# Pairs of blocks from block 9 instead of 5, weight differences in single blocks, y's addition ahead of the maxima

### What does this kernel compute?

```python
x = L0_attn_x                      # (4, 8192, 1024) float32
# layer 0: linear recurrence over time with 64 states
u = einsum('bld,nd->bln', layernorm(x), W_in)
h[t] = h[t-1] * Abar + u[t] * Bbar
x = x + einsum('bln,dn->bld', h * C_param, W_out)
# feed-forward, 1024 -> 4096 -> 1024, both weights ternary
def bitlinear(x, w):               # activations: round(x * 127 / max|x| of the row)
    return quant_act(x) @ quant_weight(w).T
x = x + bitlinear(gelu(bitlinear(layernorm(x), w1)), w2)
```

### What does the change do?

Pairs begin at block 9 (12 pairs of 33 blocks where there were 14; 11 where there were 13 on the odd cores), so blocks 5 to 8 become single ones. The twelve `wdiff` are put three to a block in blocks 4 to 6 (one group stays in block 2), and the four `wdiff3` go between the maxima of block 8. `mix` is split into `addy` and `requant`; in pairs `addy` of block c0+2 stands ahead of most maxima of the pair. Block 2 is rounded on VectorE (`hquant`) instead of ScalarE (`k2round`). The blocks' front (statistics, recurrence, y, rounding) of block c0+2 of pair 0 is made before the pairs. GpSimd's list is stretched in the same way (left out below, with the matching conditions on ScalarE).

```diff
@@ -25,7 +25,7 @@
 VE_TILES = (0, 4)
-PAIR0 = 5
+PAIR0 = 9
...
@@ -261,21 +261,31 @@
             load(7)
             txn(6)
             tk1(4)
+            load(8)
             tk2(3)
-            load(8)
             tk1(5)
-            txn(7)
-            tk1(6)
-            tk2(4)
+            for b in range(4, 7):
+                txn(b + 3)
+                load(b + 5)
+                tk1(b + 2)
+                tk2(b)
+            txn(10)
+            load(12)
+            tk1(9)
+            tk2(7)
+            txn(11)
+            txn(12)
+            load(13)
+            tk1(10)
+            tk2(8)
             for q in range(pairs(own)):
                 c0, c1 = PAIR0 + 2 * q, PAIR0 + 2 * q + 1
-                if q == 0:
-                    load(9)
-                    load(10)
+                if q > 0:
+                    load(c0 + 4)
+                    if c1 + 2 < own:
+                        txn(c1 + 2)
                 else:
-                    load(c0 + 4)
-                if c1 + 2 < own:
-                    txn(c1 + 2)
+                    load(c1 + 4)
                 if c0 + 4 < own:
                     txn(c0 + 4)
                 if c0 + 2 < own:
...
@@ -541,7 +557,6 @@
             for gi in range(4, 8):
                 gelu(2, gi)
             hbf(4)
-            k2round(2)
             for gi in range(4):
                 gelu(3, gi)
             xnorm(6)
@@ -552,12 +567,24 @@
             gelu(3, 7)
             k2round(3)
             hbf(6)
-            for gi in range(4):
-                gelu(4, gi)
-            xnorm(7)
+            for b in range(4, 8):
+                for gi in range(4):
+                    gelu(b, gi)
+                xnorm(b + 3)
+                for gi in range(4, 8):
+                    gelu(b, gi)
+                hbf(b + 3)
+                k2round(b)
+            xnorm(11)
+            gelu(8, 0)
+            gelu(8, 1)
+            gelu(8, 2)
+            hbf(11)
+            gelu(8, 3)
+            xnorm(12)
             for gi in range(4, 8):
-                gelu(4, gi)
-            k2round(4)
+                gelu(8, gi)
+            k2round(8)
 
...
@@ -720,19 +747,25 @@
                 D_().then_inc(S["scan"], 1)
 
             def mix(c):
+                addy(c)
+                requant(c)
+
+            def addy(c):
                 v.wait_ge(S["y"], c + 1)
+                v.tensor_tensor(x_of(c), xb_of(c), py, ALU.add)
+                D_().then_inc(S["x2"], 1)
+
+            def requant(c):
                 xx = x_of(c)
                 xc, k1h, k1b = (xce, k1he, k1be[c]) if c < 2 else (xcs, k1s[c % 2], k1s[c % 2])
-                if c >= PAIR0 + 2:
-                    v.wait_ge(S["M4"], 4 * ((c - PAIR0) // 2))
-                v.tensor_tensor(xx, xb_of(c), py, ALU.add)
-                D_().then_inc(S["x2"], 1)
                 v.bn_stats(st3[:, 0, :], xx[:, 0:512])
                 v.bn_stats(st3[:, 1, :], xx[:, 512:1024]); D_()
                 v.bn_aggr(mv2, st3); D_()
                 if c >= 1:
                     v.wait_ge(S["inv2"], c)
                 v.tensor_scalar(ve2, mv2[:, 1:2], EPS, None, op0=ALU.add).then_inc(S["ve2"], 1)
+                if c > PAIR0 + 2:
+                    v.wait_ge(S["M4"], 4 * ((c - PAIR0) // 2))
                 v.tensor_scalar(xc, xx, mv2[:, 0:1], None, op0=ALU.subtract); D_()
                 v.tensor_reduce(amx, xc, AX.X, ALU.max, apply_absolute_value=True); D_()
                 v.wait_ge(S["inv2"], c + 1)
@@ -775,13 +808,15 @@
                 else:
                     v.tensor_copy(a2_of(c, n), f)
                 D_()
-                if c < 2:
+                if c < 3:
                     v.tensor_scalar(q, r, 127.0, None, op0=ALU.mult); D_()
                 else:
                     v.tensor_scalar(q, r, 127.0, None, op0=ALU.mult).then_inc(S["hs"], n)
 
             def hquant(c):
                 hscale(c)
+                if c == 2:
+                    v.wait_ge(S["hT0"], 16)
                 v.tensor_scalar(k2h[c % 2], h_of(c), two(sc2, c), MAGIC, op0=ALU.mult, op1=ALU.add)
                 D_().then_inc(S["k2h"], 1)
                 v.tensor_scalar(k2b[c % 2], k2h[c % 2], -MAGIC, None,
...
@@ -931,38 +966,57 @@
             hmax(2, 2)
             wdiff(0, 2)
             hmax(2, 3)
-            hscale(2)
+            hquant(2)
             scan(4)
             fin(1)
             stats(6)
-            wdiff(1, 0)
             hmax(3, 0)
-            wdiff(1, 1)
             hmax(3, 1)
             scan(5)
             mix(4)
             hmax(3, 2)
             hmax(3, 3)
             hscale(3)
-            wdiff(1, 2)
-            wdiff(2, 0)
-            wdiff(2, 1)
             mix(5)
             scan(6)
-            fin(2)
-            stats(7)
-            wdiff(2, 2)
-            hmax(4, 0)
-            wdiff(3, 0)
-            hmax(4, 1)
-            wdiff(3, 1)
-            mix(6)
-            hmax(4, 2)
-            wdiff(3, 2)
-            hmax(4, 3)
-            hscale(4)
-            for j in range(4):
-                wdiff3(j)
+            for b in range(4, 7):
+                fin(b - 2)
+                stats(b + 3)
+                hmax(b, 0)
+                wdiff(b - 3, 0)
+                hmax(b, 1)
+                wdiff(b - 3, 1)
+                addy(b + 2)
+                hmax(b, 2)
+                hmax(b, 3)
+                hscale(b)
+                scan(b + 3)
+                requant(b + 2)
+                wdiff(b - 3, 2)
+            fin(5)
+            stats(10)
+            hmax(7, 0)
+            hmax(7, 1)
+            mix(9)
+            hmax(7, 2)
+            hmax(7, 3)
+            hscale(7)
+            scan(10)
+            stats(11)
+            mix(10)
+            fin(6)
+            scan(11)
+            stats(12)
+            hmax(8, 0)
+            wdiff3(0)
+            hmax(8, 1)
+            wdiff3(1)
+            mix(11)
+            hmax(8, 2)
+            wdiff3(2)
+            hmax(8, 3)
+            hscale(8)
+            wdiff3(3)
             xsums(0)
             for q in range(pairs(own)):
                 c0, c1 = PAIR0 + 2 * q, PAIR0 + 2 * q + 1
@@ -976,14 +1030,14 @@
                 def add12(j):
                     addto(4 * q + j, c0, j, 1, pq[j % 2], "M3", "sn2", "a12")
 
-                fin(3 if q == 0 else c1 - 4)
+                fin(PAIR0 - 2 if q == 0 else c1 - 4)
                 add11(0)
                 add22(0)
-                if c0 + 2 < own:
+                if q > 0 and c0 + 2 < own:
                     scan(c0 + 2)
                 add11(1)
                 add12(0)
-                if c1 + 2 < own:
+                if q > 0 and c1 + 2 < own:
                     stats(c1 + 2)
                 add22(1)
                 add11(2)
@@ -999,6 +1053,8 @@
                 add22(3)
                 if c1 + 2 < own:
                     scan(c1 + 2)
+                if q > 0 and c0 + 2 < own:
+                    addy(c0 + 2)
                 hmax(c0, 1)
                 hmax(c1, 2)
                 add12(3)
@@ -1006,8 +1062,8 @@
                 hmax(c1, 3)
                 hmax(c0, 3)
                 hscale(c0, 2)
-                if c0 + 2 < own:
-                    mix(c0 + 2)
+                if q > 0 and c0 + 2 < own:
+                    requant(c0 + 2)
                 if c1 + 2 < own:
                     mix(c1 + 2)
                 if q > 0:
...
@@ -1082,14 +1138,14 @@
 
             def mm2(c, lo=0, hi=32):
                 po = pout if c < PAIR0 or c % 2 else pout2
-                period = (c - 3) // 2 if c % 2 else (c - 4) // 2
+                period = (c - PAIR0) // 2 + 1
                 bank = 3 if c < PAIR0 or c % 2 else 4
                 if lo == 0:
                     t.wait_ge(S[f"hT{c % 2}"], 16 * (c // 2 + 1))
-                    if c >= 4 and period < pairs(own):
+                    if c >= PAIR0 - 1 and period < pairs(own):
                         t.wait_ge(S["g21"], 4 * period + bank)
                         t.wait_ge(S["a12"], 4 * period + bank)
-                    elif c >= 4:
+                    elif c >= PAIR0 - 1:
                         t.wait_ge(S["out"], c - 1)
                     elif c >= 1:
                         t.wait_ge(S["out"], c)
@@ -1147,10 +1203,25 @@
             mmy(5)
             mm2(2, 16, 32)
             mmu(6)
-            mm1(4, 0, 4)
-            mmy(6)
-            mm1(4, 4, 8)
-            mm2(3)
+            for b in range(4, 7):
+                mm1(b, 0, 4)
+                mmy(b + 2)
+                mm1(b, 4, 8)
+                mmu(b + 3)
+                mm2(b - 1)
+            mm1(7, 0, 4)
+            mmy(9)
+            mm1(7, 4, 8)
+            mmu(10)
+            mm2(6, 0, 16)
+            mmy(10)
+            mm2(6, 16, 32)
+            mm1(8, 0, 2)
+            mmu(11)
+            mm1(8, 2, 6)
+            mmy(11)
+            mm1(8, 6, 8)
+            mm2(7)
 
             def prod(bank, a, w, start, sem):
```

(6 more changed lines are left out.)

### Where does the old version spend its time?

How to read it: one execution, slowest core, us unless ns; L and a number is a source line. 1 busy time by engine, 2 the same in 40 slices (tenths; PEclk the granted TensorE clock), 3 DMA queues, 4 the chain that set the end, 5 groups by cost and what they waited for, 6 DMA issues and landing times.

```text
span 1154.7 us, 14631 instructions; the slowest of 8 cores (1129.3 to 1154.7 us)
## 1 busy us (share of the span) xinstructions
PE 952.9 (83%) x4366; PEld 418.3 (36%) x4366; DVE 738.4 (64%) x1158; ACT 642.0 (56%) x608; POOL 105.1 (9%) x163
## 2 busy tenths in 40 slices
PE   0115628789595999999999999999999999999996
PEld 0102213334242444444444444444444434444442
DVE  0258886978684758575757576767676767666600
ACT  2279880452365656565656565656565656565550
POOL 1003030101000000000000000000000000000000
PEclk9999959889797999999999999999999999999998
DMA  6936724233415152526252525353434353423150
GB/s 193 332 115 263 320 72 120 64 74 92 100 19 128 19 116 68 112 71 110 74 108 76 103 81 99 85 97 84 97 85 96 83 97 85 96 69 85 44 110 36
DMA packets 213958, 120.59 MB, mean 104 GB/s; under 512 B 203184, under 2 KB 203184, under 8 KB 211824
## 3 DMA queue, kind: packets, MB, share of 16 engines
q1 hardware_dynamic: 206096, 66.08, 28.6%
q0 software_dynamic: 7776, 53.48, 12.7%
HBM read 51.38 MB, written 17.30 MB: 59 GB/s over the span
## 4 chain that ended last, share of the span: by engine, by line
PE 55%; DVE 17%; DVEq 10%; issue 7%; DMA 6%; ACT 3%; SPq 1%; ACTq 1%; POOL 0%; POOLq 0%
PE pw L1100 28%; PE pw L1157 20%; PE pr L1157 4%; DVE sm L760 4%; DMA BIG<-woutT 3%; DVEq L768 2%; DVE BIG L728 2%; DMA BIG<-w2t 2%; DVEq L704 2%; DVEq L891 1%; ACT BIG L432 1%; DVE BIG L820 1%; ACT BIG L437 1%; DVEq L720 1%; DVE sm L737 1%
## 5 line engine op out<-in xcount | busy, mean ns | idle before, releaser
L1100 PE MATMUL pw<-BIG 128*128 128x512 fp8e4 x2112 | 485.2, 391 | 21.5 <-DMA BIG<-BIG 19.7
L1157 PE MATMUL pw<-BIG 128*128 128x512 fp8e4 x1344 | 309.6, 382 | 27.6 <-DVE BIG L794 27.6
L1100 PEld LDWEIGHTS pw<-BIG 128*128 128x128 bf16 x2112 | 209.2, 100 | 288.5 <-issue 57.7
L567 ACT COPY BIG<-pw 128x512 f32<-128x512 f32 x168 | 98.0, 584 | 217.6 <-PE pw L1157 217.4
L1157 PEld LDWEIGHTS pw<-BIG 128*128 128x128 f16 x1344 | 131.1, 98 | 191.6 <-issue 38.5
L760 DVE TENSOR_REDUCE sm<-BIG 128x1 f32<-128x1024 f32 x132 | 156.0, 1210 | 12.6 <-ACT BIG L451 8.5
L532 ACT ACTIVATE BIG<-BIG,sm 128x4096 f16<-128x4096 f32 x31 | 117.6, 3794 | 59.3 <-DVE sm L781 59.3
L924 DVE TENSOR_TENSOR BIG<-pw,BIG 128x512 f32<-128x512 f32 x112 | 77.1, 689 | 104.7 <-ACT BIG L567 66.6
L571 ACT ACTIVATE BIG<-BIG,sm 128x512 f32<-128x512 f32 x168 | 119.3, 719 | 43.8 <-DVE BIG L924 43.8
L535 ACT ACTIVATE BIG<-BIG,sm 128x4096 bf16<-128x4096 f16 x31 | 115.0, 3708 | 2.9
L794 DVE SCALAR_TENSOR_TENSOR BIG<-pw,sm,BIG 128x1024 f32<-128x1024 f32 x33 | 42.3, 1283 | 89.4 <-PE pw L1100 86.4
(11 more groups left out here) (108 smaller groups left out, 685.7 us busy)
## 6 DMA issues: line engine op xcount, KB each, us to landing
out<-BIG POOLq DMA_DIRECT2D x33, 512.0 KB, 3.6
BIG<-w1t POOLq DMA_DIRECT2D x8, 2048.0 KB, 36.2
BIG<-w2t POOLq DMA_DIRECT2D x8, 2048.0 KB, 17.8
BIG<-xh SPq DMA_DIRECT2D x28, 512.0 KB, 4.4
BIG<-xh POOLq DMA_DIRECT2D x5, 512.0 KB, 5.2
BIG<-BIG SPq DMA_TRANSPOSE x95, 3.4
BIG<-winT SPq DMA_DIRECT2D x1, 256.0 KB, 27.2
BIG<-woutT SPq DMA_DIRECT2D x1, 256.0 KB, 31.0
```

Of the source, the lines that this page charges most:

```text
L567: s.copy(dst, src).then_inc(S[sem], 1)
L1100: i = t.matmul(po[:, d * 512:(d + 1) * 512], k2T[c % 2][:, m, :], t2T[m // 4][:, m % 4, d * 512:(d + 1) * 512], start=(m == 0), stop=(m == ...
L1157: m = t.matmul(bank, a[:, k, :], w[:, k, :], start=start and k == 0, stop=k == 3, skip_group_check=not start)
```

### What were the times without the change?

| | before |
|---|---|
| time, median of 3 runs (us) | 1154.92 (1152.42 to 1156.62) |
| profiled execution (us) | 1156.52 |
| its span, slowest core 0 (us) | 1154.7 |
| spans of cores 0 to 7 (us) | 1154.7, 1129.3, 1148.6, 1145.0, 1146.8, 1139.1, 1152.1, 1138.1 |
| TensorE matmul busy (us, share of span) | 952.9, 83% |
| VectorE busy | 738.4, 64% |
| ScalarE busy | 642.0, 56% |
| GpSimd busy | 105.1, 9% |

### Did it help?

New time over old: 0.9541, so faster.

| | before | after |
|---|---|---|
| time, median of 4 runs each (us) | 1155.58 (1152.42 to 1156.62) | 1103.56 (1098.98 to 1129.44) |
| ratio of the times | | 0.9541, 95% interval 0.9501 to 0.9581 |
| profiled execution (us) | 1156.52 | 1105.01 |
| its span, slowest core 0 (us) | 1154.7 | 1103.4 |
| mean granted clock of core 0 | 0.946 | 0.968 |

The change made the kernel 4.6% faster, by 52 us where 36 had been forecast. One run of the kernel after, that of 1129.44 us, had a die at a lower clock than the other; the ratio leaves it out.

A forecast was written before the change was run, and what follows sets the result against it. TensorE was taken to set the pace where the change acts. The terms, 1155 - 25.5 - 12 - 3 - 2 - 2 + 6.7, gave 1117 us; with a possibly lower clock 1119 was predicted, 1105 to 1134 in 8 of 10 cases.

The forecast's parts named there:

- y's wait goes in all pairs: TensorE's wait for the addition freeing y's bank goes in all 13 pairs that have it, 13 x 1.96 = 25.5 us.
- The step that failed: the clock: Clock 0.96 in the window without a wait, 0.99 in the other; a never-pausing TensorE may get less: 1117 became 1119.
- the clock behind a long gap that is lost: Eight matmuls after a gap take 3.57 us instead of about 1.7; a lost gap gives back some 2 us more.
- The first pair's gap shrinks: TensorE's 14.3 us gap at the first pair shrinks to some 2 us, with differences made under block 8's `mm1`: 12 less.
- The second pair's gap keeps some 10 us: At the second pair, 13.3 us becomes about 10, 3 us less: one `mix` leaves the chain, two transpositions meet.
- Block 2's rounding on VectorE: Rounding block 2 on VectorE should give 2 us, by the prediction's own estimate.
- Four single blocks for two pairs: Two pairs become four single blocks, adding 32 matmuls at 0.21 = 6.7 us on TensorE; VectorE has room under them.
- The rival in which VectorE's weight differences stall TensorE 8 us in each of these blocks: Blocks 4 to 8 stall 40 us and the clock takes back y's 25: about 1183 us; chance of slower 0.03.

### Why was the prediction right in direction and too small in size?

**The main cause.** In every pair TensorE stood 1.9 to 2.2 us waiting for VectorE to free y's bank. Behind that gap the clock fell to its lower level, on the slowest core in all 12 pairs that have 96 matmuls behind it, so that these took 22.4 to 22.6 us where they take 20.89; over the eight cores it fell behind 81 of 92 such gaps. With the addition ahead of the maxima both are gone: a pair takes 54.42 us where it took 58.04. The addition moved alone, with pairs still from block 5, brought the kernel to 1112.2 us, beside 1152.6 for the kernel before on the same chip. The whole change brought it from 1155.6 to 1103.6 us. With all of the change but this one move the kernel took 1133.4 us.

**y's wait goes in all pairs: right.** Forecast 25.5 us by the waits; the trace shows 25.6 us before and none after. The wait in the first pair, though, was worth nothing by itself: with the addition moved alone, the gap at the second pair grew from 13.29 to 15.28 us.

**The step that failed: the clock.** The prediction saw a clock of 0.96 in the window without a wait and 0.99 in the one with it, took the lower clock for the price of density, and added 2 us in case a TensorE that never pauses were granted less. It was the other way round. The window of 0.96, from 405 to 434 us, held the end of the clock's fall behind the wait that ended at 402.9 us, in the window before. In steps of 2 us (length, busy us, granted clock, DMA share, GB/s) the clock was 0.79, then 0.50, the lower level of 1.2 GHz, then 0.85, and 1.00 again from 409 us:

```profile
403.00:405.00 2.00, 2.00 (x8) 0.79 0.03 8
405.00:407.00 2.00, 2.00 (x6) 0.50 0.00 0
407.00:409.00 2.00, 2.00 (x9) 0.85 0.00 0
```

In the kernel after, TensorE is busy for all of 292 us at 1.00. The missing term is the clock lost behind y's wait. On core 0 the 12 stretches of 96 matmuls behind it took 270.3 us, where they take 12 x 20.89 = 250.7 at the full clock: 19.6 us. The same prediction knew the fall behind the long gaps of 14.3 and 13.3 us, and had only not asked whether a gap of 1.9 us does the same. It does: with an added wait of 2.3 us in ten pairs and no other change of order the kernel after went from 1103.6 to 1136.8 us, 23.3 us of waits and 12.3 us of slower matmuls on its slowest core, where the two add up to 2 us more than the core's growth of 33.5. A gap of 0.68 us does not (1111.0 us, and 20.89 us in every stretch). So where the prediction had added 2 us for the clock, the clock gave back 19.6. The 2 us that it took off for the clock behind a long gap that is lost did not come: both gaps shrank and neither went, and the eight matmuls behind them still took 3.50 and 3.57 us, beside 3.57 before. The Trainium skill, "TensorE: Matmul & The Clock Gate", section "Part 1: The HAM clock gate (the "warmup" mystery)", says that the throttled state is the default and that activity releases it; by that rule a busier TensorE has the higher clock, and the traces agree, with a mean of 0.946 before and 0.968 after on core 0.

**The first pair's gap shrinks: right.** Forecast about 2 us of 14.3, measured 3.17: with the weight differences made under the last single block's products, only the sums of the activations (from 410.74 us) and the output addition (to 413.78 us) are left behind these products. The prediction had not counted the sums.

**The second pair's gap keeps some 10 us: nearly.** It is 12.15 us. One block's rounding had gone from VectorE's chain, but the transposition of the block that is left stood in the DMA queue behind the large one of the hidden layer, and VectorE waited 8.25 us for it where it had waited 3.37. The prediction had seen that the two meet, and priced it too low.

**What was missed on the other side: a new gap of 5.54 us** in block 8, where TensorE waits for a transposed input. Its transposition is issued at 378.9 us, right behind block 7's large one (373.98 us, 4.79 us to issue). Block 2's rounding on VectorE took 2.35 + 1.23 us where ScalarE had taken 3.80 + 3.71, and cut the gap within block 3's products from 10.7 to 7.3 us, a gain of 3.4 where 2 had been put down as an estimate without a row. All waits outside y's fell by 42.4 - 31.2 = 11.2 us; the prediction had 12 + 3 + 2 = 17.

**Four single blocks for two pairs: right.** Forecast 6.7 us by the matmuls. A single block takes 28.94 us (302.40 less 273.46, the starts of two blocks' output products), two of them 57.9 against 54.42 for a pair: 3.5 us each time, 6.9 in all. The rival in which VectorE's weight differences stall TensorE 8 us in each of these blocks did not come about: from 231 to 376 us TensorE is busy without a gap.

**The account.** For core 0, in the two profiled executions: 25.6 (y's waits) + 19.6 (the clock behind them) + 11.2 (other waits) - 6.9 (single blocks) = 49.5 us of 1154.7 - 1103.4 = 51.3. Without the clock's term it would be 29.9. The clock's term is about 1 us low: from the first of the 12 stretches to the last (403.46 to 1042.76 us) eleven pairs took 639.3 us, which is 11 x 54.42 + 21.6 of waits + 19.1, where the lengthened stretches among them give 18.1.

The late start of the pairs and the spread differences are worth less than y's move, and how much depends on it. With y's move made, the profiled executions give 4.6 us: at the same stretch of blocks 11 and 12 the kernel with all of the change stands at 503.3 us and that with y's move alone at 507.9 us, and they keep this distance to the end (993.1 and 997.7); the medians, 1103.6 and 1112.2, differ by 8.7. With y's addition late they are worth 1152.6 - 1133.4 = 19 us, as two pairs fewer have the wait and the clock fell behind fewer of the gaps that are left (52 of 76 where it had been 81 of 92).

**What stays open.** Of equal gaps some lose the clock and some do not: at 1.8 to 2.2 us, with the addition put back, 52 of 76. The outcomes are not scattered. On core 0 with the addition put back two gaps lose the clock, six keep it and two lose it; with the added wait the ten stretches take 22.58, 22.58, 22.28, 22.03, 20.89, 22.58, 22.54, 21.98, 20.89 and 22.58 us, and the other cores go through much the same steps. So it seems to matter when a gap falls. The Trainium skill, "TensorE: Matmul & The Clock Gate", says in the section named above that the gate's window is free-running, and so not tied to the kernel's own times. That would fit, but no run here moved gaps of one length in time to test it.

### What carries over to other kernels?

A short wait of TensorE that returns in every round has to be priced with the matmuls behind it (here mostly 1.1 to 1.7 us more where the clock fell, behind waits of 1.8 to 2.6 us, and nothing behind waits of 0.7), by comparing equal runs of matmuls with and without the wait in front. Where a window shows a lower granted clock and no wait, look for a gap at the end of the window before. Taking a semaphore's signal early in a long list of VectorE's work (here one addition ahead of five maxima) can be worth more than a better overlap of whole stages. Do not count on a gap so removed where a longer gap follows that has another cause.

### What did the runs show of the hardware?

Gaps of one kind in an otherwise dense stream, and the 96 matmuls of 128x512 behind them, counted over the eight cores of one profiled execution each:

| gap | lengthened (over 20.9 us) | time where lengthened |
|---|---|---|
| none (the kernel after) | 0 of 76 | |
| none (the kernel before with y's addition ahead) | 0 of 92 | |
| 0.7 to 1.0 us (addition between maxima and scales) | 0 of 76 | |
| 1.8 to 2.2 us (the kernel after with the addition put back) | 52 of 76 | 22.58 us |
| 1.9 to 2.2 us (the kernel before) | 81 of 92 | 22.1 to 22.6 us |
| 2.3 to 2.6 us (wait added to the kernel after) | 64 of 76 | 22.0 to 22.6 us, once 23.5 |

A stretch that is not lengthened takes 20.89 us. Where the clock was lost it was full again some 6 us behind the gap (from 525 us, for the gap that ended at 519.0), at a price of mostly 1.7 us, nearly as much as the wait itself. Where it was kept the gap cost only its own length: on core 1 of the kernel before, the last five stretches behind waits of 1.88 us took 20.89 us. Cores with the same role fell on different sides of this in the same execution: behind the gap at some 750 us of the kernel before, the 96 matmuls took 22.55 us on core 0 and 20.89 on core 2.
